# A mixture-of-experts convolution layer: its first steps laid out by hand, its last chunk finished in halves

## The chip, the cores and the metric

The kernel runs on one core of one Trainium2 chip. The metric is the time of one execution on the device in microseconds, less is better. Before the change it is 1771.41 us, the median of three runs (1771.06 to 1773.02).

## What is computed

x has 16 images of 256 channels and 64x64 pixels, in float32. The first 128 channels go through a shared path, the other 128 through two of four experts, which a router chooses for each image. Both results meet in a 1x1 convolution, and x is added.

```
x_s, x_d = x[:, :128], x[:, 128:]
h = silu(dwconv3(x_s, sw_dw) * sbn1_s + sbn1_b)
out_s = silu(conv1x1(h, sw_pw) * sbn2_s + sbn2_b)
g = silu(mean(x_d, (2, 3)) @ rw1.T + rb1)
probs = softmax(g @ rw2.T + rb2); top two of four -> gate
expert e: h = silu(conv1x1(x_d, we) * s1 + b1)          # 128 -> 256 channels
          h = silu(dwconv3(h, wd) * s2 + b2)
          eout = conv1x1(h, wp) * s3 + b3 + x_d          # 256 -> 128
out_d = sum over e of gate[e] * eout[e]
out = conv1x1(concat(out_s, out_d), pw) * bn_s + bn_b + x
```

## The kernel before

An image is cut into four chunks of 16 rows (1024 pixels), so there are 64 steps, one chunk each. The two chosen experts have 512 middle channels, which are four blocks of 128. Blocks 0 and 1 have their 3x3 depthwise convolution on VectorE: nine taps, each one instruction over the chunk, summed in the PSUM tensors acc0 and acc1 (block 0's centre tap is ScalarE's, line 640). Block 2 has it on ScalarE (products, line 630) and GpSimd (sums, line 446). Block 3 and the shared path have it on TensorE as small matmuls over data that DMAs put into slots (h_slot, x_slot; line 851), whose results go through ScalarE in four parts and through DMAs into channel order ("unshuffle", line 361).

For a step TensorE runs four expands (line 837, ScalarE drains them at 603 and 609), the two slot convolutions conv and sconv, the projection proj (line 903, sixteen records; VectorE drains it in two halves into out_d, line 778), the shared 1x1 convolution spw (line 875, ScalarE drains it into out_s, line 679), and two final products, m = 0 and 1 (line 915, VectorE adds bias and x in place, line 791; SP stores, lines 401 and 403). All these use two PSUM tensors mm0 and mm1 in turn: plan_psum numbers the groups in TensorE's order, and a group waits until the one two places ahead of it is drained.

Each engine has an order written out by hand (PE_ORDER and so on, lines 88 to 110) of operations with a lag; step k runs each for chunk k + lag where that exists. The first steps are the same lists with the absent chunks left out. Engines are in order; so is SP, which issues all DMAs, and a waiting load holds the ones behind it.

The router of an image needs the sums of x_d over all its chunks. ScalarE makes them from copies of x_d in x_sum, a tensor of two slots; the load of chunk k waits for sum k - 2. TensorE multiplies them (router, line 924, logit, line 933), VectorE compares, GpSimd does some thirty tiny instructions (route; part 12 writes idx, line 499), then SP reads idx and loads the weights of both experts into sel0 and sel1 (line 391), 333 and 593 KB, counted on one semaphore. Expands wait for it. The static weights, stat, are SP's first load, 744.5 KB; the setup on VectorE and TensorE (lines 812, 961) needs them, and the router stands behind it on TensorE. Then six x_sum loads stand ahead of the first x_d load.

In the last step proj(63) comes ahead of spw(63), and both finals and two whole stores follow.

## Time and profile before

| | us |
|---|---|
| median of three runs | 1771.41 |
| profiled execution | 1772.22 |
| its span | 1770.40 |
| TensorE busy (97% of the span) | 1716.8 |
| VectorE busy (89%) | 1570.5 |
| ScalarE busy (89%) | 1568.1 |
| GpSimd busy (74%) | 1309.7 |

The page gives each engine's busy time over the whole span. Since stages differ, the table of stretches, which gives the same by stretch with TensorE's granted clock (1.00 is 2.4 GHz, 0.5 is 1.2 GHz), and the timelines say more. The DMA queue moves 389 MB and is busy for 68.6% of the span.

### The profile page before, as it was taken

To read this page: it belongs to the slowest core of one execution; us is meant where nothing else is said; L and a number is where in the kernel's file an instruction comes from. 1 tells how busy PE (TensorE), PEld (TensorE's weight loads), DVE (VectorE), ACT (ScalarE), POOL (GpSimd) and SP (SyncE) were. 2 spreads that over 40 slices of the span, in tenths; PEclk is the share of its full clock that TensorE was granted. 3 is DMA by queue.
4 is the path that set the end of the run, shared out by engine and by line. 5 is a ranking of instruction groups with operands and counts; after the bars stand their busy time and mean duration, and the time that the engine had idled before them with its cause. 6 is when DMAs were issued, how large, how long until landed. Compare 5 with 4: busy or idle time off the path is not lost.

```text
span 1770.4 us, 33482 instructions
## 1 busy us (share of the span) xinstructions
PE 1716.8 (97%) x11684; PEld 781.5 (44%) x11684; DVE 1570.5 (89%) x1460; ACT 1568.1 (89%) x1890; POOL 1309.7 (74%) x1028
## 2 busy tenths in 40 slices
PE   3799999999999999999999999999999999999997
PEld 1344444444444444444444444444444444444443
DVE  1799989999999999999989899999989989899995
ACT  4999999989999999989999999999999999888972
POOL 1878777777777778777777777778777787777772
PEclk9999999999999999999999999999999999999999
DMA  6756867767676776867667676776767668666552
GB/s 212 237 202 205 251 222 232 228 224 233 222 240 222 238 226 213 252 216 243 221 220 242 219 241 217 243 223 218 243 221 241 221 216 245 199 222 203 186 179 107
DMA packets 207672, 391.47 MB, mean 221 GB/s; under 512 B 23056, under 2 KB 154128, under 8 KB 199312
## 3 DMA queue, kind: packets, MB, share of 16 engines
q1 hardware_dynamic: 207504, 389.32, 68.6%
q8 instruction: 94, 1.54, 0.3%
q14 instruction: 74, 0.61, 0.1%
HBM read 185.80 MB, written 67.11 MB: 143 GB/s over the span
## 4 chain that ended last, share of the span: by engine, by line
PE 93%; DVE 2%; ACT 2%; issue 1%; DMA 1%; POOL 0%; SPq 0%; DVEq 0%; ACTq 0%; POOLq 0%
PE mm L915 25%; PE mm L903 25%; PE mm L837 24%; PE mm L851 13%; PE mm L875 6%; DVE acc L765 2%; DMA x_sum<-x 1%; ACT prod L630 1%; ACT h L603 0%; DMA sel<-experts 0%; PE mm L933 0%; PE mm L924 0%; ACT h L653 0%; DVE x_d L791 0%; ACT x_sum L572 0%
## 5 line engine op out<-in xcount | busy, mean ns | idle before, releaser
L446 POOL TENSOR_TENSOR part_sum<-part_sum,prod 128x1008 f32<-128x1008 f32 (+3 forms) x512 | 1191.0, 2326 | 384.9 <-ACT prod L630 359.4
L765 DVE SCALAR_TENSOR_TENSOR acc<-h,sel,acc 128x1008 f32<-128x1008 f32 (+3 forms) x1024 | 1248.4, 1259 | 17.0 <-ACT h L603 7.0
L630 ACT ACTIVATE prod<-h,sel 128x1008 f32<-128x1008 f32 (+3 forms) x512 | 569.2, 1126 | 0.0
L837 PE MATMUL mm<-x_d,sel 128*128 128x512 f32 x1024 | 485.4, 598 | 21.0 <-DMA sel<-experts 11.8
L903 PE MATMUL mm<-h,proj_w 128*128 128x512 f32 x1024 | 458.2, 600 | 4.1 <-ACT h L653 3.0
L837 PEld LDWEIGHTS mm<-x_d,sel 128*128 128x128 f32 x1024 | 195.7, 192 | 268.4 <-issue 211.9
L603 ACT ACTIVATE h<-mm,sel 128x1024 f32<-128x1024 f32 x192 | 231.0, 1203 | 84.0 <-PE mm L837 83.9
L903 PEld LDWEIGHTS mm<-h,proj_w 128*128 128x128 f32 x1024 | 189.8, 190 | 235.4 <-issue 232.8
L915 PE MATMUL mm<-out_s,pw_s 128*128 128x512 f32 x512 | 248.2, 607 | 6.6 <-ACT out_s L679 4.2
L915 PE MATMUL mm<-out_d,pw_s 128*128 128x512 f32 x512 | 241.4, 594 | 0.0
L653 ACT ACTIVATE h<-acc,sel 128x1024 f32<-128x1024 f32 x128 | 153.9, 1202 | 13.9 <-DVE acc L765 13.9
L915 PEld LDWEIGHTS mm<-out_d,pw_s 128*128 128x128 f32 x512 | 97.7, 191 | 123.5 <-issue 123.5
L791 DVE SCALAR_TENSOR_TENSOR x_d<-mm,fbias,x_d 128x1024 f32<-128x1024 f32 x64 | 82.2, 1284 | 78.8 <-PE mm L915 78.8
L915 PEld LDWEIGHTS mm<-out_s,pw_s 128*128 128x128 f32 x512 | 91.8, 189 | 126.2 <-issue 64.8
L662 ACT ACTIVATE conv_out<-mm,sel 128x256 f32<-128x256 f32 x256 | 142.8, 558 | 0.0
L851 PE MATMUL mm<-h_slot,sel 64*32 64x256 f32 x4096 | 125.3, 379 | 1.1 <-ACT sconv_out L670 1.1
L851 PE MATMUL mm<-x_slot,stat 64*32 64x256 f32 x4096 | 125.4, 379 | 0.3 <-ACT h L603 0.2
L670 ACT ACTIVATE sconv_out<-mm,stat 128x256 f32<-128x256 f32 x256 | 123.2, 567 | 0.0
L875 PE MATMUL mm<-h2s,stat 128*128 128x512 f32 x256 | 120.3, 592 | 0.0
L609 ACT ACTIVATE h_rows<-mm,sel 128x512 f32<-128x512 f32 x128 | 93.6, 783 | 26.0 <-PE mm L837 26.0
L679 ACT ACTIVATE out_s<-mm,stat 128x1024 f32<-128x1024 f32 x64 | 77.2, 1206 | 44.3 <-PE mm L875 44.3
L756 DVE TENSOR_SCALAR acc<-h,sel 128x1024 f32<-128x1024 f32 x64 | 82.4, 1287 | 33.1 <-ACT h L653 17.8
(65 smaller groups left out, 867.0 us busy)
## 6 DMA issues: line engine op xcount, KB each, us to landing
x_slot<-xs SPq DMA_DIRECT2D x64, 1056.0 KB, 5.6
h_slot<-h_rows SPq DMA_DIRECT2D x512, 132.0 KB, 2.6
x_sum<-x SPq DMA_DIRECT2D x64, 512.0 KB, 6.8
x_d<-x SPq DMA_DIRECT2D x64, 512.0 KB, 4.3
h<-conv_out SPq DMA_DIRECT2D x256, 128.0 KB, 2.5
h2s<-sconv_out SPq DMA_DIRECT2D x256, 128.0 KB, 2.0
x_res<-x SPq DMA_DIRECT2D x64, 512.0 KB, 3.8
out<-x_res SPq DMA_DIRECT2D x64, 512.0 KB, 3.0
```

The lines of the kernel that those rows point to most:

```text
L446: nc.gpsimd.tensor_tensor(total, total, prod[:, (n - 1) % PRODS, rows, x0:x1], ALU.add).then_inc(pool_add, 1)
L603: nc.scalar.activation(h[:, b, ROWS * c:ROWS * (c + 1), :].rearrange("p y w -> p (y w)"), src, ACT.Silu, bias=bias, scale=scale).then_inc( ...
L630: nc.scalar.activation(dst[:, r0 - ROWS * c:r1 - ROWS * c, x0:x1], h[:, POOL_BLOCK, r0 + dy:r1 + dy, x0 + dx:x1 + dx], ACT.Copy, scale=wei ...
L653: nc.scalar.activation(h2[:, b, :], src.rearrange("p y w -> p (y w)"), ACT.Silu, bias=weights(par, b // 2, X_B2 + b % 2), scale=weights(pa ...
L662: nc.scalar.activation(conv_out[:, j, :], mm[plan[("conv", k)][0]][:, QUARTER * j:QUARTER * (j + 1)], ACT.Silu, bias=weights(par, 1, X_TB ...
L670: nc.scalar.activation(sconv_out[:, j, :], mm[plan[("sconv", k)][0]][:, QUARTER * j:QUARTER * (j + 1)], ACT.Silu, bias=stat[:, S_TB + j:S_ ...
L765: nc.vector.scalar_tensor_tensor(dst, src, w, dst, ALU.mult, ALU.add).then_inc(dve_tap[b], 1)
L837: mmul = nc.tensor.matmul(ps[:, HALF * n:HALF * (n + 1)], weights(par, b // 2, X_EXP + P * (b % 2), P), x_d[:, par, ROWS * c + ROWS // 2 * ...
L851: mmul = nc.tensor.matmul(ps[32 * gc:32 * (gc + 1), at:at + QUARTER], w[rows, 32 * (2 * g + d):32 * (2 * g + d + 1)], slots[rows, g, :, d: ...
L875: mmul = nc.tensor.matmul(columns(ps[:, HALF * o:HALF * (o + 1)]), stat[:, S_SPW:S_SPW + P], natural(h2s[:], o), start=True, stop=True)
L903: mmul = nc.tensor.matmul(dst, proj_w[:, par, b // 2, P * (b % 2):P * (b % 2 + 1)], src, start=(b == 0), stop=(b == BLOCKS - 1))
L915: mmul = nc.tensor.matmul(ps[:, HALF * n:HALF * (n + 1)], pw_s[:, half, P * m:P * (m + 1)], src[:, HALF * n:HALF * (n + 1)], start=(half = ...
```

## The change

It has two parts. The first steps of each engine, and of SP, are written out as lists (PE_FIRST and so on), up to about chunk 3; program() runs such a list and then the old order without what the list has done. In these, the x_d chunks of image 0 are loaded first, stat after them, and the sums of image 0 are made from x_d, so that its four x_sum loads are gone. The experts' weights come in two requests with a semaphore each, in the first image slot 1 first. The tap or product that first reads the next chunk's rows (number 6, BELOW) waits for them, where number 1 (or product 0) did. VectorE's memset of hid comes ahead of that of h_rows, and ScalarE's table load waits for it alone.

The second part is the last chunk. spw(63) comes ahead of proj(63). The final products go into acc0 and acc1, which the taps have left, out_s's share first: m = 1 ahead of the projection, m = 0 between its halves. The projection goes by halves of rows rather than by odd and even rows, with block 0 last, and each half is finished, output and stored by itself: four outputs of 512 columns and four stores. The diff, cut to what matters here (each engine's loop now runs program() over its list, as TensorE's at the end):

```diff
+LAST = STEPS - 1
...
+BELOW = 6
 PRODS = 3
+EARLY = 1
+LAST_BLOCKS = (1, 3, 2, 0)
...
-            ("fetch", 8), ("load_sum", 11), ("store", 1, -2), ("fill_slots", 3), ("load_xd", 6))
+            ("fetch", 0, 8), ("fetch", 1, 8), ("load_sum", 11), ("store", 1, -2), ("fill_slots", 3),
+            ("load_xd", 6))
...
+PE_FIRST = (("router", 3), ("logit", 3), ("router", 7), ("expand", 2, 0), ("expand", 3, 0), ("expand", 1, 0),
+            ("expand", 0, 0), ("expand", 2, 1), ("expand", 3, 1), ("expand", 2, 2), ("expand", 1, 1),
+            ("expand", 0, 1), ("expand", 3, 2), ("expand", 0, 2), ("expand", 2, 3), ("expand", 3, 3),
+            ("expand", 1, 2), ("conv", 0), ("sconv", 0), ("logit", 7), ("expand", 1, 3), ("expand", 0, 3),
+            ("proj", 0), ("spw", 0), ("conv", 1), ("final", 0, 0), ("final", 1, 0), ("sconv", 1), ("proj", 1),
+            ("expand", 1, 4), ("expand", 2, 4), ("expand", 3, 4), ("expand", 0, 4), ("expand", 3, 5), ("sconv", 2),
+            ("spw", 1), ("conv", 2), ("final", 0, 1))
+ACT_FIRST = (("sum", 0), ("sum", 1), ("sum", 2), ("sum", 3), ("hidden", 3), ("sum", 4), ("sum", 5), ("sum", 6),
+             ("silu", 3), ("sum", 7), ("hidden", 7), ("expand", 2, 0), ("prod", 0, 0), ("expand", 3, 0),
+             ("prod", 1, 0), ("expand", 1, 0), ("prod", 2, 0), ("expand", 0, 0), ("prod", 3, 0), ("expand", 2, 1),
+             ("expand", 3, 1), ("prod", 4, 0), ("center", 0, 0), ("expand", 2, 2), ("prod", 5, 0),
+             ("expand", 1, 1), ("prod", 6, 0), ("expand", 0, 1), ("prod", 7, 0), ("expand", 3, 2), ("prod", 8, 0),
+             ("expand", 0, 2), ("expert", 1, 0), ("expand", 2, 3), ("expand", 3, 3), ("prod", 0, 1),
+             ("expand", 1, 2), ("sum", 8), ("conv", 0, 0), ("prod", 1, 1), ("conv", 1, 0), ("shared_hidden", 0, 0),
+             ("conv", 2, 0), ("shared_hidden", 1, 0), ("conv", 3, 0), ("shared_hidden", 2, 0), ("sum", 9),
+             ("shared_hidden", 3, 0), ("prod", 2, 1), ("expert", 0, 0), ("expert", 2, 0), ("expand", 1, 3),
+             ("prod", 3, 1), ("center", 0, 1), ("prod", 4, 1), ("expand", 0, 3), ("prod", 5, 1), ("silu", 7),
+             ("prod", 6, 1), ("sum", 10), ("prod", 7, 1), ("shared_out", 0), ("prod", 8, 1), ("conv", 0, 1),
+             ("conv", 1, 1), ("conv", 2, 1), ("conv", 3, 1), ("prod", 0, 2), ("expert", 1, 1), ("expert", 0, 1),
+             ("prod", 1, 2), ("expert", 2, 1), ("center", 0, 2), ("shared_hidden", 0, 1), ("prod", 2, 2),
+             ("shared_hidden", 1, 1), ("prod", 3, 2), ("prod", 4, 2), ("shared_hidden", 2, 1), ("prod", 5, 2),
+             ("shared_hidden", 3, 1), ("sum", 11), ("prod", 6, 2), ("expand", 1, 4), ("prod", 7, 2),
+             ("expand", 2, 4), ("expand", 3, 4), ("prod", 8, 2), ("expand", 0, 4), ("prod", 0, 3),
+             ("expand", 3, 5), ("shared_hidden", 0, 2), ("shared_hidden", 1, 2), ("shared_hidden", 2, 2),
+             ("shared_hidden", 3, 2), ("shared_out", 1), ("prod", 1, 3), ("conv", 0, 2), ("expert", 1, 2),
+             ("conv", 1, 2), ("conv", 2, 2), ("conv", 3, 2), ("prod", 2, 3), ("expert", 0, 2),
+             ("shared_hidden", 0, 3), ("shared_hidden", 1, 3), ("shared_hidden", 2, 3), ("prod", 3, 3),
+             ("shared_hidden", 3, 3), ("expert", 2, 2))
...
+DVE_FIRST = (("compare", 3), ("invert", 0, 3), ("tap", 1, 0, 0), ("tap", 1, 1, 0), ("tap", 1, 2, 0),
+             ("tap", 1, 3, 0), ("tap", 1, 4, 0), ("tap", 1, 5, 0), ("tap", 0, 1, 0), ("tap", 0, 2, 0),
+             ("tap", 0, 3, 0), ("tap", 1, 6, 0), ("tap", 0, 4, 0), ("tap", 1, 7, 0), ("tap", 1, 8, 0),
+             ("tap", 0, 5, 0), ("invert", 1, 3), ("tap", 0, 6, 0), ("tap", 1, 0, 1), ("tap", 1, 1, 1),
...
+POOL_FIRST = (("route", 0, 3), ("route", 1, 3), ("route", 2, 3), ("route", 3, 3), ("route", 4, 3), ("route", 5, 3),
...
+SP_FIRST = (("load_xd", 0), ("load_xd", 1), ("load_xd", 2), ("load_xd", 3), ("load_stat", 0), ("load_sum", 4),
+            ("load_sum", 5), ("load_xd", 6), ("load_sum", 6), ("load_sum", 7), ("fetch", 1, 3), ("load_res", 0),
+            ("fetch", 0, 3), ("load_res", 1), ("load_slots", 0), ("load_xd", 5), ("load_sum", 8), ("load_xd", 4),
+            ("fill_slots", 0), ("load_xd", 7), ("load_sum", 9), ("load_sum", 10), ("load_slots", 1),
+            ("unshuffle_conv", 0), ("unshuffle_sconv", 0), ("fill_slots", 1), ("load_sum", 11), ("fetch", 1, 7),
+            ("fetch", 0, 7), ("unshuffle_conv", 1), ("store", 0, 0), ("store", 1, 0), ("load_slots", 2),
...
+ROUTER = ("router", "logit", "hidden", "silu", "compare", "invert", "route", "fetch")
...
+def program(first, order):
+    yield from first
+    done, lags = set(first), [item[-1] for item in order]
+    for k in range(-max(lags), STEPS - min(lags)):
+        for *name, lag in order:
+            c = k + lag
+            if not 0 <= c < STEPS or (*name, c) in done or name[0] in ROUTER and not last_chunk(c):
+                continue
+            if (*name, c) in ENDING:
+                continue
+            if (*name, c) == ("proj", LAST):
+                yield ("spw", LAST)
+            if name[0] not in AHEAD or not guest(name[0], c):
+                yield (*name, c)
+ENDING = {("spw", LAST), *((name, m, LAST) for name in ("final", "store") for m in range(2))}
...
-        sel_in = [sem(f"sel_in{p}") for p in range(2)]
+        sel_in = [[sem(f"sel_in{p}{s}") for s in range(K)] for p in range(2)]
...
             def load_sum(k):
+                if k < CHUNKS:
+                    return
                 c = k % CHUNKS
...
-            def fetch_experts(k):
+            def fetch_expert(k, s):
                 i_static = k // CHUNKS
                 par = i_static % 2
                 sp.wait_ge(pool_route, N_POOL * i_static + POOL_IDX)
@@ -386,11 +481,9 @@
                 if i_static >= 2:
                     sp.wait_ge(pe_proj, 2 * CHUNKS * (i_static - 1))
                     sp.sem_inc(sp_passed, 1)
-                for s in range(K):
-                    e = sp.value_load(idx[0:1, s:s + 1], min_val=0, max_val=E - 1)
-                    sp.dma_start((sel0, sel1)[s][:, par, :],
-                                 experts[s][bass.ds(e, 1), :, :].rearrange("a p l -> (a p) l")
-                                 ).then_inc(sel_in[par], 16)
+                e = sp.value_load(idx[0:1, s:s + 1], min_val=0, max_val=E - 1)
+                sp.dma_start((sel0, sel1)[s][:, par, :],
+                             experts[s][bass.ds(e, 1), :, :].rearrange("a p l -> (a p) l")).then_inc(sel_in[par][s], 16)
...
+            def store_last(n, half, m):
+                c, par, r = LAST % CHUNKS, (LAST // CHUNKS) % 2, ROWS // 2 * half
+                sp.wait_ge(dve_out[m], LAST + 1 + n)
+                sp.sem_inc(sp_passed, 1)
+                dst = out[LAST // CHUNKS, P * m:P * (m + 1), ROWS * c + r:ROWS * c + r + ROWS // 2, :]
+                if m == 0:
+                    sp.dma_start(dst, x_res[:, LAST % 2, r:r + ROWS // 2, :]).then_inc(st_s[LAST % 2], 16)
+                else:
+                    sp.dma_start(dst, x_d[:, par, ROWS * c + r:ROWS * c + r + ROWS // 2, :]).then_inc(st_d[par][c], 16)
+            for name, *arg, k in program(SP_FIRST, SP_ORDER):
+                if name == "load_stat":
+                    sp.dma_start(stat[:], shared).then_inc(stat_in, 16)
+                if name == "load_xd":
+                    load_xd(k)
...
+            for n, half in enumerate((1, 0)):
+                for m in range(2):
+                    store_last(n, half, m)
             for s in range(2):
-                sp.wait_ge(st_s[s], 16 * STEPS // 2)
+                sp.wait_ge(st_s[s], 16 * (STEPS // 2 + (s == LAST % 2)))
                 for c in range(CHUNKS):
-                    sp.wait_ge(st_d[s][c], 16 * B // 2)
+                    sp.wait_ge(st_d[s][c], 16 * (B // 2 + (s == (B - 1) % 2 and c == LAST % CHUNKS)))
...
             def sum_x(k):
-                act.wait_ge(xsum_in[k % 2], per_two(k))
-                if k >= CHUNKS:
+                src = x_sum[:, k % 2]
+                if k < CHUNKS:
+                    src = x_d[:, 0, ROWS * k:ROWS * (k + 1), :].rearrange("p y w -> p (y w)")
+                    act.wait_ge(xd_in[0][k], 16)
+                else:
+                    act.wait_ge(xsum_in[k % 2], per_two(k - CHUNKS))
                     act.wait_ge(pe_router, k // CHUNKS)
                 if k >= 1:
                     act.wait_ge(act_sum, k)
-                nc.scalar.activation(x_sum[:, k % 2], x_sum[:, k % 2], ACT.Copy,
+                nc.scalar.activation(x_sum[:, k % 2], src, ACT.Copy,
                                      accum_out=xsum[:, k % CHUNKS:k % CHUNKS + 1]).then_inc(act_sum, 1)
...
-                    later = k + 1 if c < CHUNKS - 1 else k
-                    act.wait_ge(act_h[POOL_BLOCK], later + 1)
+                    act.wait_ge(act_h[POOL_BLOCK], k + 1)
...
+                    if n == BELOW and c < CHUNKS - 1:
+                        act.wait_ge(act_h[POOL_BLOCK], k + 2)
...
-            act.wait_ge(stat_in, 16)
             act.wait_ge(setup, 1)
-            nc.scalar.activation(warm[:], stat[:, 0:1], ACT.Silu).then_inc(act_warm, 1)
-            run(ACT_ORDER, step)
+            nc.scalar.activation(warm[:], hid[:], ACT.Silu).then_inc(act_warm, 1)
...
-                if t == 1:
-                    later = k + 1 if c < CHUNKS - 1 else k
-                    dve.wait_ge(act_h[b], later + 1)
+                if t == BELOW and c < CHUNKS - 1:
+                    dve.wait_ge(act_h[b], k + 2)
...
+                if k == LAST:
+                    rows = slice(ROWS * c + ROWS // 2 * half, ROWS * c + ROWS // 2 * (half + 1))
+                    nc.vector.scalar_tensor_tensor(out_d[:, HALF * half:HALF * (half + 1)].rearrange("p (m w) -> p m w", w=W),
+                                                   x_d[:, par, rows, :], gate_sum[:, par, :], src,
+                                                   ALU.mult, ALU.add).then_inc(dve_outd, 1)
+                    return
...
+            def output_last(n, half, m):
+                c, par, r = LAST % CHUNKS, (LAST // CHUNKS) % 2, ROWS // 2 * half
+                dve.wait_ge(pe_final[m], LAST + 1 + n)
+                if m == 0:
+                    dve.wait_ge(xres_in[LAST % 2], per_two(LAST))
+                    place = x_res[:, LAST % 2, r:r + ROWS // 2, :]
+                else:
+                    dve.wait_ge(dve_outd, 2 * (LAST + 1))
+                    place = x_d[:, par, ROWS * c + r:ROWS * c + r + ROWS // 2, :]
+                nc.vector.scalar_tensor_tensor(place, acc[m][:, r:r + ROWS // 2, :], fbias[:, par, m:m + 1], place,
+                                               ALU.add, ALU.add).then_inc(dve_out[m], 1)
+            nc.vector.memset(hid[:], 1.0).then_inc(setup, 1)
             nc.vector.memset(h_rows[:], 0.0).then_inc(pads_zero, 1)
-            nc.vector.memset(hid[:], 1.0).then_inc(setup, 1)
...
-                pe.wait_ge(sel_in[par], 16 * K * (k // PAIR + 1))
+                pe.wait_ge(sel_in[par][b // 2], 16 * (k // PAIR + 1))
...
+            def final_last(m, half=None):
+                ps = acc[m][:].rearrange("p y w -> p (y w)")
+                if half is None:
+                    pe.wait_ge(act_h2[m], LAST + 1)
+                    pe.wait_ge(act_outs, LAST + 1)
+                    for n in range(2):
+                        nc.tensor.matmul(ps[:, HALF * n:HALF * (n + 1)], pw_s[:, 0, P * m:P * (m + 1)],
+                                         out_s[:, HALF * n:HALF * (n + 1)], start=True, stop=False)
+                else:
+                    pe.wait_ge(dve_outd, 2 * LAST + 2 - half)
+                    cols = slice(HALF * half, HALF * (half + 1))
+                    nc.tensor.matmul(ps[:, cols], pw_s[:, 1, P * m:P * (m + 1)], out_d[:, cols],
+                                     start=False, stop=True).then_inc(pe_final[m], 1)
+            def proj_last():
+                k, par = LAST, (LAST // CHUNKS) % 2
+                ps = mm[plan[("proj", k)][0]]
+                pe.wait_ge(*drained(("proj", k)))
+                final_last(EARLY)
+                for half in (1, 0):
+                    cols = slice(HALF * half, HALF * (half + 1))
+                    for n, b in enumerate(LAST_BLOCKS):
+                        if b != PE_BLOCK:
+                            pe.wait_ge(act_h2[b], k + 1)
+                            mmul = nc.tensor.matmul(ps[:, cols], proj_w[:, par, b // 2, P * (b % 2):P * (b % 2 + 1)],
+                                                    h2[:, b, cols], start=(n == 0), stop=(n == BLOCKS - 1))
+                            continue
+                        pe.wait_ge(h2n_in, 16 * PARTS * (k + 1))
+                        for o in range(2):
+                            src = natural(h2[:, b], o)[:, :, PAIRS // 2 * half:PAIRS // 2 * (half + 1), :]
+                            dst = ps[:, cols].rearrange("p (m o x q) -> p o q m x", o=2, q=2, x=CPAIRS)[:, o]
+                            nc.tensor.matmul(dst, proj_w[:, par, b // 2, P * (b % 2):P * (b % 2 + 1)], src,
+                                             start=False, stop=False)
+                    mmul.then_inc(pe_proj, 1)
+                    if half == 1:
+                        final_last(1 - EARLY)
+                for half in (1, 0):
+                    for m in range(2):
+                        final_last(m, half)
...
+            for name, *arg, k in program(PE_FIRST, PE_ORDER):
+                if name == "proj" and k == LAST:
+                    proj_last()
+                elif name == "proj":
+                    proj(k)
```

## Rows read from the trace of the kernel before

**Rows 1.** table of stretches: length, engines' busy us (x count), granted clock, DMA share, GB/s
```profile
28.60:79.30 50.70, 39.00 (x322) 17.74 (x322) 29.04 (x30) 45.57 (x59) 31.62 (x30) 0.93 0.69 234
...
185.86:212.34 26.48, 26.48 (x188) 11.99 (x180) 24.63 (x24) 24.54 (x30) 19.44 (x13) 1.00 0.83 254
```

**Rows 2.** TensorE's timeline: start, length, operation, count, idle time and releaser
```profile
28.66 12.95 PE L837 MATMUL mm<-x_d,sel 128*128 128x512 f32 x24 [11.80 <-DMA sel<-experts]
...
61.45 8.22 PE L837 MATMUL mm<-x_d,sel 128*128 128x512 f32 x12 [5.51 <-ACT conv_out L662]
...
79.31 7.13 PE L903 MATMUL mm<-h,proj_w 128*128 128x512 f32 x16 [1.16 <-ACT h L603]
...
105.80 7.13 PE L903 MATMUL mm<-h,proj_w 128*128 128x512 f32 x16
...
123.17 1.96 PE L851 MATMUL mm<-x_slot,stat 64*32 64x256 f32 x64
```

**Rows 3.** chain that ended last, in order of time, its first part: start, length, what
```profile
1.66 6.54 DMA x_sum<-x
...
9.46 4.82 DMA x_sum<-x
...
15.51 0.39 PE mm L924 x8
...
21.07 0.20 POOL idx L499
...
22.33 0.36 SPq L391
...
23.46 5.07 DMA sel<-experts
```

**Rows 4.** timeline of all engines, the setup
```profile
5.34 0.69 DVE L812 TENSOR_TENSOR pw_s<-stat 128x512 f32<-128x512 f32 x1
...
6.17 0.98 PE L961 MATMUL mm<-stat,pw_s 128*128 128x4 f32 x4 [6.17 <-DVE pw_s L812]
```

**Rows 5.** ScalarE's timeline ahead of the first projection
```profile
32.45 1.46 ACT L609 ACTIVATE h_rows<-mm,sel 128x512 f32<-128x512 f32 x2 [1.45 <-PE mm L837]
...
66.37 1.20 ACT L653 ACTIVATE h<-acc,sel 128x1024 f32<-128x1024 f32 x1
...
67.47 1.13 ACT L630 ACTIVATE prod<-h,sel 128x1008 f32<-128x1008 f32 x1
...
68.49 1.20 ACT L603 ACTIVATE h<-mm,sel 128x1024 f32<-128x1024 f32 x1
...
71.66 1.45 ACT L609 ACTIVATE h_rows<-mm,sel 128x512 f32<-128x512 f32 x2
...
72.98 1.24 ACT L653 ACTIVATE h<-part_sum,sel 128x1024 f32<-128x1024 f32 x1
...
74.11 1.94 ACT L670 ACTIVATE sconv_out<-mm,stat 128x256 f32<-128x256 f32 x4
```

**Rows 6.** chain that ended last, its last part
```profile
1744.45 1.21 ACT h L653
...
1745.80 8.80 PE mm L903 x16
...
1764.85 1.28 DVE x_d L791
```

**Rows 7.** timeline of all engines, the last chunks
```profile
1744.32 1.28 DVE L791 SCALAR_TENSOR_TENSOR x_d<-mm,fbias,x_d 128x1024 f32<-128x1024 f32 x1
```

**Rows 8.** table of stretches around idle times of TensorE
```profile
60.60:67.40 6.80, 5.95 (x8) 2.56 (x9) 6.63 (x6) 6.12 (x9) 6.50 (x6) 0.52 0.83 262
...
1718.30:1723.70 5.40, 5.40 (x16) 2.10 (x24) 4.61 (x5) 1.89 (x4) 3.38 (x2) 0.68 0.49 194
...
1745.80:1750.20 4.40, 4.40 (x7) 1.84 (x8) 0.00 (x0) 0.00 (x0) 0.00 (x0) 0.61 0.02 4
```

**Rows 9.** DMA issues of the last 4.4 us: KB each, median us to landing
```profile
out<-x_d SPq DMA_DIRECT2D x1, 512.0 KB, 3.7
```

217 lines of the change are left out of this document (109 added, 108 removed).

## The prediction

> **What bounds the kernel now.** I read the table of stretches first. In a middle step TensorE is busy for 26.48 of 26.48 us, while VectorE has 24.63, ScalarE 24.54 and GpSimd 19.44 [rows 1]. TensorE's timeline shows the same from the first projection on: proj(0) starts at 79.31, proj(1) at 105.80, sconv(3) at 123.17, with no idle time between [rows 2]. So between about 79 us and the last chunks the time is the count of matmuls, and the change does not alter that count. What it can win are TensorE's idle times and half-clock times at the two ends. At the front they are large: in 28.60 to 79.30 TensorE has 39.00 of 50.70 us [rows 1], part of that at half clock, and its first expand starts only at 28.66, after 11.80 us of idle time [rows 2]. The back is taken up in part 3.
>
> **Part 1, up to the first expand.** The chain of waits [rows 3] tells what set 28.66. Chunk sums 2 and 3 of the first image wait for their own DMAs, one after the other, because x_sum has two slots and each load waits for an earlier sum (DMA part 9.46 to 14.28). The router starts at 15.51, idx is ready 5.76 us later (21.27), the first expert load is issued at 22.33, 1.06 later, and the last lands at 28.53.
> After the change the sums read x_d, whose four loads have no slot to wait for, but stat is now fifth in the queue. Before, 1.81 MB (stat and two x_sum) took from the first issue, 0.75, to 8.20 [rows 3]. Now 2.10 MB of x_d (0.29 more) are there at about 9.1, and stat (0.76 MB by its shape) later. At 1.05 MB over the old 1.81 and the 335 GB/s that those transfers kept once started (an estimate from 1.81 MB in some 5.4 of the 7.45 us), stat lands at 11.3. From the start of pw_s, at stat's landing, to the end of the bias matmuls is 1.81 us (5.34 to 7.15, [rows 4]); so the router starts at 13.1, not 15.5: now it is stat that comes last, the fourth sum being done at 10.4. Then 5.76 to idx (18.9) and 1.06 to the issue (19.9). Both earlier loads that SP must pass, sums 6 and 7, wait for ScalarE's sums 4 and 5; I place those at 15 and 16, ahead of idx, so they hide. If they did not, each would cost up to the 4.82 of an x_sum load. The slot-1 load is fetched first and alone: 5.07 is its row, with slot 0 (0.34 MB, about 1.1 us) in front of it; 4.0 to 5.1, I take 4.6. First expand: 24.6, a gain of 4.1.
>
> **Part 2, from the first expand to proj(0).** ScalarE paces this stretch, as its rows run nearly back to back [rows 5]. The first result reached it 3.8 us after the first expand started (28.66 [rows 2], 32.45 [rows 5]; the matmuls between were at half rate, 24 in 12.95 us where the middle has 16 in 7.13), so it starts at 28.4. What the new list puts ahead of proj(0), that is up to ("expand", 1, 3), which frees the bank: 11 expands at 1.09, 4 of block 3 at 1.32, 12 products at 1.03, one centre at 1.03, 3 expert outputs at 1.10, 2 sums at about 1.04, and 8 conv and shared parts at 0.47. The pitches are start-to-start from [rows 5] (centre and sum have the products' pitch; the parts are the four in 1.94). Sum 39.5. I add 1.0 for waits (before, ScalarE was idle 5.1 of the 50.70 us [rows 1], but it met TensorE too early more often). So proj(0) starts at 69.0, against 79.31. Old and new lists have issued nearly the same TensorE work by sconv(3): from proj(0) the old needed 43.86 us [rows 2], the new list has 2 proj, 2 spw-sized, 3 final, 5 expands and 4 slot convs, also 43.8. Walking ScalarE's list past it, conv parts (2) drain sconv(3)'s bank 0.8 us after TensorE could have used it. Sconv(3) at 113.7 instead of 123.17: **head gain 9.5**. VectorE must have block 1's eight taps of chunk 0 after the first, at 1.2 each and after six more of its own, ready for expert 1; by hand that is 1 us early. GpSimd's adds for chunk 1 end about level with expert 2. The waits moved to tap and product 6 (BELOW) are what allow taps to start one expand earlier; they add no instruction. After the list the fixed order takes over. ScalarE then is some 0.6 us later against TensorE than before; its idle time of 1.9 us a step [rows 1] takes that up.
>
> **Part 3, the end.** VectorE's last tap lets ScalarE start expert 0 at 1744.45 in both. Before: proj from 1745.80, 8.80 long, then spw, the shared output and the eight final matmuls, output 1.28 from 1764.85, then 4.3 to the end at 1770.40 [rows 6]. Now spw comes ahead of proj, two out_s products of block 1 and three of four projection blocks need not wait for block 0. But ScalarE runs expert 0 first and the shared output behind it, so out_s is there at 1744.45 + 1.10 + 1.21 = 1746.8, and final_last(1), which waits for it, stands ahead of every projection matmul. (The other wait there, VectorE's output of chunk 62, ends earlier, at 1745.60 [rows 7].) So TensorE's 15.45 us of remaining work less spw's 1.72 runs from 1746.9: 13.73 to 1760.6 at full clock. Then half an output, 0.75, instead of 1.28, and a half store: 0.26 MB less, about 0.7 of the 4.3, so 3.6. End 1765.1 at full clock, a gain of 5.3.
> The clock: after the wait ending at 1745.80 the mean granted clock was 0.61 for 4.40 us, mostly the lower of its two levels, 1.2 GHz, and proj took 8.80 rather than the 7.13 of the middle [rows 2, 6, 8]; in 1718.30 to 1723.70, after a shorter wait, it was 0.68 [rows 8]. TensorE will stand idle here from 1744.5 to 1746.9, much like before those two, so I take the 1.7 again. **Tail gain 3.6.**
> The Trainium skill (TensorE: Matmul & The Clock Gate, What's actually happening) says the half rate is the default and activity releases it; by that rule the loss after a gap is certain, and the rows of both tail gaps agree. The halved stores are against the Trainium skill's rule (DMA: Bandwidth & Descriptors, Bandwidth) of batching to 1 MiB; with its fit of 2.0 us plus bytes over 436 GB/s, an estimate from that page, a half store lands 0.6 us sooner, not later, and only the last one counts. The row here, one whole store in 3.7 us [rows 9], has no half-sized partner.
>
> **Sum.** 9.5 + 3.6 = 13.1. The profiled execution took 1772.22 (span 1770.40), so 1759.1; against the median 1771.41 it is 1758.3.
>
> **Rivals.**
> (a) Half clock in the head too. Between sconv(0), ending near 59, and expand(1,3) near 64, TensorE has only the logit matmul, since the bank waits for the conv parts. An idle time of 5.51 us before [rows 2] was followed by a granted clock of 0.52 over 6.80 us [rows 8]. Up to 3.4 us are lost, of which proj(0)'s wait for ScalarE hides some 1.4: 2.0, giving 1760.3. Against it: such a gap here is cut in two by the logits.
> (b) Late start: the expert load queues behind the sum loads, slots and x_d, or sconv(3)'s slots land late. 5 us in all: 1763.3.
> (c) The tail keeps full clock, and the 1.0 of waits is not there: 15.8, 1755.6.
> (d) Slower: the lists leave the engines in another phase, and TensorE stops being dense in the middle. It must lose 13.1 + 3.5 us over the 60 steps that follow, 0.28 a step. The place would be the banks that ScalarE drains; it decides once ScalarE's or VectorE's lag regrows each step, and for that their 24.5 busy would have to become over 26.5. Nothing makes their instructions longer; at 0.35 a step it would be 1779.
> (e) The head does not do what it says: ScalarE's total to proj(0) stays, so only the router's start counts and is then waited away, and the tail's gap eats its gain: under 3 us, 1769.
>
> **How the numbers follow.** Forecast 0.55, (a) 0.18, (b) 0.12, (c) 0.08, (d) 0.04, (e) 0.03. A measurement tells 0.2%, 3.5 us, from nothing: faster 0.93, same 0.03, slower 0.04. The range takes in (a), (b) and (c) and the bounds of the expert load, the clock and the waits: best 11.5 + 5.5 = 17, worst 5 + 2 = 7, so 1754 to 1764.5. (d), (e) and a rest of (b), under 2 in 10, are left out.
>
> **What would show it.** In the new trace: router near 13.1, first expand near 24.6, proj(0) near 69, sconv(3) near 113.7, no TensorE wait in the middle; from expert 0's start to the span's end 22 us instead of 25.95, with a low clock in its first 4 us. A first expand past 27, or a TensorE idle time in most steps after 120, would make it wrong.

## The result, and the profile after

The changed kernel takes 1759.12 us (median, 1757.72 to 1760.00) against 1771.24 (1770.66 to 1773.02) before: a ratio of 0.993, 95% interval 0.992 to 0.994. The forecast was 1758.3, its range 1754.0 to 1764.5. The profiled execution took 1758.92, its span 1757.1, where before had 1772.22 and 1770.40.

TensorE's timeline of the kernel after, up to sconv(3) (start, length, operation, count, idle time ahead of it and what ended it); it answers to [rows 2] and, for the router, [rows 3]:

```profile
11.49 0.99 PE L1097 MATMUL mm<-stat,pw_s 128*128 128x4 f32 x4 [11.49 <-DVE pw_s L913]
12.41 0.37 PE L1081 MATMUL mm<-xsum,stat 128*16 128x1 f32 x8
...
25.39 6.97 PE L951 MATMUL mm<-x_d,sel 128*128 128x512 f32 x12 [2.38 <-DMA sel<-experts]
...
62.75 0.58 PE L1090 MATMUL mm<-stat,hid 17*128 17x4 f32 x2 [2.67 <-ACT conv_out L767]
64.70 6.08 PE L951 MATMUL mm<-x_d,sel 128*128 128x512 f32 x8 [1.37 <-ACT sconv_out L775]
70.62 7.03 PE L1017 MATMUL mm<-h,proj_w 128*128 128x512 f32 x16
...
90.14 7.13 PE L1017 MATMUL mm<-h,proj_w 128*128 128x512 f32 x16
...
108.47 1.98 PE L989 MATMUL mm<-h2s,stat 128*128 128x512 f32 x4 [0.33 <-ACT h_rows L713]
...
115.90 1.96 PE L965 MATMUL mm<-x_slot,stat 64*32 64x256 f32 x64
```

The first expand starts at 25.39 instead of 28.66, proj(0) at 70.62 instead of 79.31, sconv(3) at 115.90 instead of 123.17. So the head gives 7.3 us, not the 9.5 of the forecast. In the middle of this profile nothing changed; TensorE's waits in 60 to 1700 us (the table of waits: total, times, longest) are three, all ahead of 109 us:

```profile
PE mm L1090 <- ACT conv_out L767: 2.7, 1, 2.7
PE mm L951 <- ACT sconv_out L775: 1.4, 1, 1.4
PE mm L989 <- ACT h_rows L713: 0.3, 1, 0.3
```

The end, in the chain that ended last (start, length, what), which answers to [rows 6]:

```profile
1737.35 0.04 ACT h L758
...
1739.79 1.95 PE acc L1029 x4
...
1750.34 3.45 PE acc L1034 x8
...
1753.81 0.75 DVE x_d L907
```

Expert 0 of the last chunk starts at 1737.35 rather than 1744.45, and from there to the span's end it takes 19.75 us instead of 25.95: the tail gives 6.2, not 3.6. The time between sconv(3) and expert 0 is 0.17 us longer than before. 7.3 + 6.2 - 0.2 = 13.3, which is the difference of the spans. The sum came out because two misses, 2.2 too much at the head and 2.6 too little at the tail, cancelled: that part of the agreement is luck. The experiments are about these two.

The granted clock around the two gaps (table of stretches: length, busy us of TensorE, its weight loads, VectorE, ScalarE, GpSimd, then clock, DMA share, GB/s):

```profile
62.75:64.70 1.95, 0.58 (x2) 0.49 (x2) 1.84 (x2) 1.95 (x5) 1.26 (x3) 0.50 0.84 251
64.70:70.70 6.00, 6.00 (x9) 2.62 (x10) 3.05 (x8) 5.38 (x6) 4.53 (x12) 0.60 0.85 264
...
1739.80:1743.00 3.20, 3.20 (x9) 1.72 (x10) 0.00 (x0) 0.00 (x0) 0.00 (x0) 1.00 0.41 161
```

After a wait of 2.67 us in the head the clock was at its lower level; after one of 2.36 us ahead of the last chunk's projection it was at full. The forecast had this the other way round.

### The profile page after: what moved, and what is told of

Its sections match the earlier page's. It is cut to its first block, busy times and chain, and to the rows that moved or that the text cites. A ratio compares the mean times of both kernels' runs of the same rounds, so it can differ in the third digit from the quotient of the medians.

```text
span 1757.1 us, 33551 instructions
## 1 busy us (share of the span) xinstructions
PE 1715.9 (98%) x11688; PEld 781.8 (44%) x11688; DVE 1572.4 (89%) x1462; ACT 1567.3 (89%) x1890; POOL 1308.3 (74%) x1028
## 4 chain that ended last, share of the span: by engine, by line
PE 93%; DVE 2%; ACT 2%; issue 1%; DMA 1%; POOL 0%; SPq 0%; ACTq 0%; DVEq 0%; POOLq 0%
PE mm L1072 25%; PE mm L1017 25%; PE mm L951 24%; PE mm L965 13%; PE mm L989 6%; DVE acc L863 2%; ACT h L707 1%; ACT prod L735 1%; DMA stat<-shared 0%; ACT h_rows L713 0%; DMA sel<-experts 0%; PE mm L1048 0%; PE mm L1090 0%; PE mm L1081 0%; DVE x_res L895 0%
## 5 line engine op out<-in xcount | busy, mean ns | idle before, releaser
L1017 PE MATMUL mm<-h,proj_w 128*128 128x512 f32 x1008 | 449.3, 599 | 0.0
L1072 PE MATMUL mm<-out_d,pw_s 128*128 128x512 f32 x504 | 237.0, 593 | 0.0
```

Of the source, the lines that this page charges most:

```text
L1017: mmul = nc.tensor.matmul(dst, proj_w[:, par, b // 2, P * (b % 2):P * (b % 2 + 1)], src, start=(b == 0), stop=(b == BLOCKS - 1))
L1072: mmul = nc.tensor.matmul(ps[:, HALF * n:HALF * (n + 1)], pw_s[:, half, P * m:P * (m + 1)], src[:, HALF * n:HALF * (n + 1)], start=(half = ...
```

## Experiments

Every kernel was timed beside the one before on the same chip, where that took 1771.30 to 1772.03 (medians). Each has one profile, of one of its executions. Most variants differ from the changed kernel by less than the 95% intervals can tell, so what they teach is mostly in the rows, and a row that differs between two variants counts only where copies of the same code agree on it.

### Do the parts add up?

e1_head_only keeps the lists and puts the old last chunk back (proj, spw, two finals, two whole stores):

```diff
-ENDING = {("spw", LAST), *((name, m, LAST) for name in ("final", "store") for m in range(2))}
+ENDING = set()
-                if name == "proj" and k == LAST:
-                    proj_last()
-                elif name == "proj":
+                if name == "proj":
```

> The changed kernel with its lists and its early sums, but the last chunk as before (spw behind proj, products in mm, two whole stores). Theory A, the two ends are separate and add up: sconv(3) stays at 115.9 us in its trace, the end takes its 25.95 us from expert 0's start, and the gain over the kernel before is 7.1 to 7.4 us, give or take 1 for the clock in the last gap. Rival B, the ends are not separate (the lists also change how the last steps run): a gain of 5 or less, or of 9 or more.

e2_tail_only is the converse: all five lists empty (SP's but for stat's load), the sums from x_sum again, the old waits at tap 1 and product 0, and the new last chunk.

```diff
-PE_FIRST = (("router", 3), ("logit", 3), ("router", 7), ("expand", 2, 0), ("expand", 3, 0), ("expand", 1, 0),
...
+PE_FIRST = ()
...
-                if t == BELOW and c < CHUNKS - 1:
-                    dve.wait_ge(act_h[b], k + 2)
+                if t == 1:
+                    later = k + 1 if c < CHUNKS - 1 else k
+                    dve.wait_ge(act_h[b], later + 1)
```

> The kernel before with the new end alone; the experts' weights still come in two requests, in the order 0, 1, and all waits are the old ones. Theory A: first expand at 28.7 and proj(0) at 79.3 as before, gain 6.2 us. The gap ahead of the last products was 3.0 us before and is 2.4 now; theory C, that the shorter gap keeps TensorE's clock: no granted clock under 1.00 after it in this trace either. Rival D, it was chance: here the clock falls after it, the products take 1.7 us more and the gain is 4.5 us.

e1 took 1765.82 (ratio 0.9968, 0.9956 to 0.9980), 6.0 us less than before; e2 1765.12 (0.9964, 0.9950 to 0.9977), 6.7 less. 12.7 together, and the whole change gave 12.1 in its own comparison and 12.6 in e9: the parts add up, and each lies on the path by itself. One thing in e1's trace was not as expected: sconv(3) is at 117.18 and not at 115.9. Its conv(1) started 1.68 us late; the paragraph on h_slot, below, comes back to that.

e2 also shows the tail's clock. TensorE's timeline of e2 at its last wait:

```profile
1747.22 3.65 PE L956 MATMUL acc<-out_s,pw_s 128*128 128x512 f32 x4 [2.35 <-ACT out_s L709]
```

The stretch behind it, in the table of stretches of e2:

```profile
1747.20:1750.70 3.50, 3.48 (x4) 1.45 (x5) 0.00 (x0) 0.00 (x0) 0.00 (x0) 0.51 0.37 149
```

It is the same wait as in the full change (2.35 and 2.36 us), ended by the same instruction, and here the four products took 3.65 us instead of 1.95: the 1.7 of the forecast, to the tenth. From expert 0 to the end e2's profiled execution needed 21.5 us, 1.8 more than the change's; it was also its slowest (1768.05, against a lowest of 1764.42). So the forecast's mechanism exists, and in the profile after it did not happen. It is the exception here: in the seven profiles with the same products behind this wait and the lists (after and e4 to e9, waits of 2.35 to 2.69 us) they took 1.95 or 1.96 us.

### What holds the head: the low clock, the bank, the expert load

Between sconv(0) and expand(1,3) TensorE waits for ScalarE to drain eight conv and shared parts, which the list mixes with a product and a sum. e4_drain_first puts the parts ahead of those:

```diff
-             ("expand", 1, 2), ("sum", 8), ("conv", 0, 0), ("prod", 1, 1), ("conv", 1, 0), ("shared_hidden", 0, 0),
-             ("conv", 2, 0), ("shared_hidden", 1, 0), ("conv", 3, 0), ("shared_hidden", 2, 0), ("sum", 9),
-             ("shared_hidden", 3, 0), ("prod", 2, 1),
+             ("expand", 1, 2), ("sum", 8), ("conv", 0, 0), ("conv", 1, 0), ("conv", 2, 0), ("conv", 3, 0),
+             ("shared_hidden", 0, 0), ("shared_hidden", 1, 0), ("shared_hidden", 2, 0), ("shared_hidden", 3, 0),
+             ("prod", 1, 1), ("sum", 9), ("prod", 2, 1),
```

> The changed kernel with one stretch of ScalarE's list in another order: the four conv and then the four shared parts of chunk 0 directly behind sum 8, product 1 and sum 9 of chunk 1 after them. Theory E, the half clock between sconv(0) and proj(0) cost 2 us: TensorE's wait from 60.1 to 64.7 shrinks to some 2.5 us, the clock stays at 1.00, expand(1,3) and expand(0,3) take 3.6 us instead of 6.1, proj(0) starts at about 69 instead of 70.6 and the time falls by 1.5 to 1.8 us. Rival F, ScalarE alone sets proj(0), whatever the clock does: its list is as long as before, proj(0) stays within 0.3 us of 70.6 and so does the time.

It took 1760.27 (0.9932, 0.9918 to 0.9946), which cannot be told from the changed kernel, and did not test what it was made for: a new wait came in. TensorE's timeline of e4:

```profile
62.72 2.86 PE L951 MATMUL mm<-x_d,sel 128*128 128x512 f32 x4 [1.44 <-ACT sconv_out L775]
67.92 3.78 PE L951 MATMUL mm<-x_d,sel 128*128 128x512 f32 x4 [2.34 <-DVE zed L832]
```

And VectorE's:

```profile
67.48 0.17 DVE L829 TENSOR_TENSOR equal<-mm,logit 128x16 f32<-128x16 f32 x1 [2.48 <-POOL proj_w L562]
```

expand(1,3) is 2 us earlier, as meant, though its four matmuls took 2.86 us and not the 1.98 of full clock: the shorter waits did not keep the clock here. And the logits of the second image share a bank with expand(0,3); VectorE frees it with compare(7), which by its semaphore waits for all of the first image's routes. The last of these, 30 and 31 (they write proj_w), stood on GpSimd behind add(1,1), which now started later. e5_drains_logit is e4 with compare(7) two taps earlier and routes 30 and 31 ahead of add(1,1):

```diff
-             ("tap", 1, 5, 1), ("tap", 1, 6, 1), ("compare", 7), ("tap", 1, 7, 1), ("tap", 1, 8, 1),
+             ("compare", 7), ("tap", 1, 5, 1), ("tap", 1, 6, 1), ("tap", 1, 7, 1), ("tap", 1, 8, 1),
...
-              ("route", 26, 3), ("route", 27, 3), ("route", 28, 3), ("route", 29, 3), ("add", 1, 1),
-              ("route", 30, 3), ("route", 31, 3), ("route", 0, 7), ("route", 1, 7), ("route", 2, 7),
+              ("route", 26, 3), ("route", 27, 3), ("route", 28, 3), ("route", 29, 3), ("route", 30, 3),
+              ("route", 31, 3), ("add", 1, 1), ("route", 0, 7), ("route", 1, 7), ("route", 2, 7),
```

> As e4_drain_first (ScalarE drains conv and shared parts of chunk 0 first), and also VectorE's compare(7) two taps earlier and GpSimd's routes 30 and 31 of image 0 ahead of its first add of chunk 1, since in e4 expand(0,3) waited 2.34 us for that compare and the compare for those routes. Theory E (half clock before proj(0) cost 2 us): no idle time of TensorE over 1.5 us between sconv(0) and proj(0), granted clock 1.00, proj(0) at 68.9, a gain of 1.7 us over the changed kernel. Rival F: the clock stays up but ScalarE holds proj(0) at 70 or later, gain under 0.5. Rival G: proj(0) comes early, but the slots of conv(1), which a DMA filled just in time, are then late and TensorE waits there instead, gain under 0.5.

1757.93 us (0.9921, 0.9908 to 0.9935), 1.2 below the changed kernel's 1759.12 by the medians; but the intervals overlap (the changed kernel's is 0.992 to 0.994), so the rows must tell. TensorE's timeline of e5:

```profile
61.00 0.38 PE L1090 MATMUL mm<-stat,hid 17*128 17x4 f32 x2 [0.74 <-ACT conv_out L767]
62.82 3.70 PE L951 MATMUL mm<-x_d,sel 128*128 128x512 f32 x8 [1.45 <-ACT sconv_out L775]
69.23 7.13 PE L1017 MATMUL mm<-h,proj_w 128*128 128x512 f32 x16 [2.70 <-ACT h L707]
...
78.62 1.96 PE L965 MATMUL mm<-h_slot,sel 64*32 64x256 f32 x64 [0.55 <-DMA h_slot<-h_rows]
```

The two expands take 3.70 us instead of 6.08, and now proj(0) waits 2.70 us for ScalarE and starts at 69.23, 0.2 behind the forecast's 69.0. ScalarE's own rows, at its draining of expand(1,3), say how much the clock had cost. In the kernel after:

```profile
68.52 1.20 ACT L707 ACTIVATE h<-mm,sel 128x1024 f32<-128x1024 f32 x1 [0.62 <-PE mm L951]
```

And in e5:

```profile
67.91 1.26 ACT L707 ACTIVATE h<-mm,sel 128x1024 f32<-128x1024 f32 x1
```

After: ScalarE stood idle for 0.62 us for the slow matmuls, and then the second expand kept TensorE until 70.78 anyway. At full clock ScalarE would have set the start: 67.9 + 1.3 = 69.2. So the low clock cost 1.4 us at proj(0). At sconv(3) only 0.65 of it is left (115.25 against 115.90), mostly because conv(1) now waits 0.55 for h_slot.

e6_fetch_pair issues the second expert request right behind the first, the load of x_res behind both:

```diff
-            ("fetch", 1, 3), ("load_res", 0), ("fetch", 0, 3), ("load_res", 1),
+            ("fetch", 1, 3), ("fetch", 0, 3), ("load_res", 0), ("load_res", 1),
```

> The changed kernel with the two expert loads of image 0 next to each other on SP, the loads of x_res behind both. The slot-1 load took 6.0 us to land, where I took 4.6. Theory H, it shares the DMA engines with the x_res load issued 0.4 us behind it: it lands in under 5.2 us, first expand 0.8 us earlier, time 0.5 to 0.9 less. Rival I, its time is its own (a load by a register's address, before its first byte): 6.0 us again, no change in time.

1757.45 us (0.9916, 0.9901 to 0.9931). The chain's link from the request to the landing, in the kernel after:

```profile
19.20 6.05 DMA sel<-experts
```

And in e6:

```profile
19.48 5.25 DMA sel<-experts
```

Between these two profiles the load differs by 0.8 us, as theory H of the expectation says. The other profiles do not bear it out. e3 has the changed kernel's order, with x_res between the two requests; the link in its chain:

```profile
19.16 5.19 DMA sel<-experts
```

And e10, described below, has e6's order:

```profile
19.59 5.70 DMA sel<-experts
```

With x_res between, the load took 6.05, 6.15, 5.19, 5.92, 5.67, 5.83 and 5.94 us (after, e1, e3, e4, e5, e8, e9); with the pair 5.25, 5.70 and 5.84 (e6, e10, e11). The means are 5.8 and 5.6, and the spread inside one order is 1.0. So it is not shown that the x_res load costs anything, and e6's time, which by its interval cannot be told from the changed kernel's, does not show it either. What is shown is that none of the ten landed in the forecast's 4.6.

e6's profiled execution (1759.96) is its slowest. There the two expands took 6.56 us, so that proj(0) started at 70.81 although the first expand started 0.5 earlier than after's, and TensorE waited three times for h_slot behind 120 us, 0.7 in all.

e7_stat_first puts stat ahead of the four x_d loads:

```diff
-SP_FIRST = (("load_xd", 0), ("load_xd", 1), ("load_xd", 2), ("load_xd", 3), ("load_stat", 0),
+SP_FIRST = (("load_stat", 0), ("load_xd", 0), ("load_xd", 1), ("load_xd", 2), ("load_xd", 3),
```

> The changed kernel with stat loaded ahead of the four x_d chunks, not behind them. Theory: stat (landed at 10.6) was last for the router, at 12.4; now chunk 3 of x_d is last, landed at 10.6, its sum takes 1.16, router at 11.9, and all up to the first expand moves by 0.5 us; time 0.5 less. Rival: sum 3 and the later x_sum loads are late by the same and nothing moves.

1760.98 us (0.9941, 0.9926 to 0.9957). All four of its times are above all six of the changed kernel's in the first comparison, though the intervals overlap: probably less gained than by the change itself. The chain of e7:

```profile
10.60 0.02 issue
10.62 1.16 ACT x_sum L676 x2
...
11.85 5.96 DMA x_sum<-x
17.81 0.02 issue
17.84 1.16 ACT x_sum L676 x2
...
20.48 6.75 DMA sel<-experts
```

The logit matmuls did start 0.6 us earlier (12.63 against 13.22), but the chunk sums started later, so the loads for sums 6 and 7, which stand on SP ahead of the expert request, waited for sums 4 and 5. The request went out at 20.48 instead of 19.20, the first expand started at 27.36. The forecast had named this price ("up to the 4.82 of an x_sum load") and placed sum 5 ahead of idx; in the kernel after that holds by 1.2 us (SP issues the two loads between 15.26 and 16.97, and idx is ready at 18.2), here it did not.

### What the end is worth

e3_blocks_first puts three projection blocks, which wait for nothing new, ahead of the shared output's first products:

```diff
-                final_last(EARLY)
                 for half in (1, 0):
                     for n, b in enumerate(LAST_BLOCKS):
+                        if half == 1 and n == 3:
+                            final_last(EARLY)
```

> The changed kernel, but in the last chunk the three projection products that wait for nothing of ScalarE's come first and the out_s products of acc1 behind them, just ahead of block 0. Theory: TensorE's wait of 2.36 us for out_s becomes one of about 1.1 for VectorE's output of chunk 62 (ends at 1738.50, TensorE's spw at 1737.4), everything behind moves up by 1.2 us, and the span by 1.2. Rival: block 0 or out_s is late instead and nothing moves, 0 us.

Its timeline has the wait cut from 2.36 to 1.12 us, ended no longer by ScalarE but by VectorE's output of chunk 62:

```profile
1739.68 1.13 PE L1049 MATMUL mm<-h,proj_w 128*128 128x512 f32 x2 [1.12 <-DVE x_d L895]
```

From expert 0's start to the end it needs 18.6 us, 1.1 less, as the theory had it. The time is 1758.84 (0.9927, 0.9913 to 0.9940), which is not distinguishable from the change's. In the profiled execution the head was 1.4 later at sconv(3) (117.27; expands 6.76 long, and conv(1) 1.22 late), which took the gain back.

e8_whole_stores keeps everything else and stores the last chunk in two whole requests:

```diff
-            for n, half in enumerate((1, 0)):
-                for m in range(2):
-                    store_last(n, half, m)
+            for m in range(2):
+                store_last(1, 0, m)
```

> The changed kernel with two whole stores behind its four half outputs, in place of four half stores. From VectorE's last output to the end took 2.5 us with half stores, 4.3 before with a whole one; I had forecast 3.6. Theory: the last store's size is all of it, so 4.3 again, and the span ends 1.8 us later. Rival: the old store was slow for another reason (three other stores just ahead of it), and it ends 0.7 us later, what 0.26 MB take at 390 GB/s.

1759.87 us (0.9928, 0.9913 to 0.9943), which by itself cannot be told from the change. The trace can: from the end of the last output to the end of the span it has 3.67 us (1756.03 to 1759.7), the change 2.54 (1754.56 to 1757.1), and the nine other profiles with half stores 2.55 to 2.63. The last stores in the tables of DMA issues (KB each, median us from issue to landing), in the kernel after:

```profile
out<-x_d SPq DMA_DIRECT2D x1, 256.0 KB, 2.0
```

And in e8:

```profile
out<-x_d SPq DMA_DIRECT2D x1, 512.0 KB, 3.1
```

Halving the last store is worth 1.1 us, between the 1.8 of e8's theory and the 0.7 of its rival. The kernel before had 4.27 us there with a whole store [rows 9]; e1, with that same ending, had 3.66. So 0.6 of the 4.27 is spread between executions, and the forecast's step, 4.3 - 0.7, took it for fixed.

### All of it, and whether the clock is chance

e9_after_again is the changed kernel once more, beside the last two; e10_combined is e5, e6 and e3 together.

> The changed kernel itself, on the same chip as the two runs that follow, so that they are compared with it directly. Every account says 1759.1 us, within 1. What it can add is on the low clock: in the changed kernel's first profile the head lost about 2 us to it and the last wait of 2.36 us none. If both come from what TensorE waited for, they repeat (expand(1,3) and expand(0,3) over 5 us long together, proj of the last chunk at full rate). If the clock after a wait of 2.4 us is left to chance, one of them can differ here.

> All edits that won time in a trace of their own, together: the eight bank-draining parts of ScalarE first (with the second image's compare and GpSimd's routes 30 and 31 in time), the two expert loads issued one behind the other, and the projection blocks that need not wait ahead of the shared output's products of the last chunk. If the head's misses are the low clock (1.4 us at proj(0)) and the load's landing (0.5 to 0.8), and the tail's wait is worth 1.1, and all lie on the path: 1759.1 - 0.7 (what is left of the clock at sconv(3)) - 0.6 - 1.1 = 1756.7. If the wait at conv(1) for h_slot's DMA takes back all that is won in the head, as one part of it did before, only the tail's 1.1 remains: 1757.5 to 1758.

e9: 1758.73 us (1756.74 to 1761.98; ratio 0.9933, 0.9920 to 0.9947). e10: 1757.08 (1756.61 to 1757.32; 0.9918, 0.9904 to 0.9931). All of e10's times are under 1757.4, and of the changed kernel's only its fastest is. But the two intervals overlap, so the 1.65 us between the medians are likely and not proved, and e6's ratio (0.9916) cannot be told from e10's. e10 expected 1756.7, or 1757.5 to 1758 if h_slot took back the head's gain; it came out between. By its median e10 is the fastest kernel here.

Now the clock: the same kernel and the same wait in two executions. TensorE's timeline of the kernel after at a wait of 2.51 us for VectorE's output:

```profile
1711.15 3.63 PE L1072 MATMUL mm<-out_s,pw_s 128*128 128x512 f32 x4 [2.51 <-DVE x_res L895]
```

The stretch behind it, in its table of stretches:

```profile
1711.20:1714.80 3.60, 3.60 (x5) 1.52 (x6) 3.60 (x4) 1.12 (x3) 3.35 (x2) 0.53 0.73 291
```

The same place in e9's timeline of TensorE:

```profile
1711.19 1.98 PE L1072 MATMUL mm<-out_s,pw_s 128*128 128x512 f32 x4 [2.51 <-DVE x_res L895]
```

And in e9's table of stretches:

```profile
1711.20:1714.80 3.60, 3.60 (x8) 1.43 (x8) 3.60 (x4) 1.16 (x3) 3.40 (x2) 1.00 0.73 291
```

The wait is equal to the hundredth, the granted clock is 0.53 in one and 1.00 in the other, the four matmuls take 3.63 and 1.98 us. Whether the clock falls after such a wait is not fixed by the kernel's schedule. At this place the eleven profiles with the new lists all have a wait of 2.50 to 2.52 us; the four matmuls behind it took 3.45 to 3.63 in after, e1, e3, e6 and e8, 1.98 or 1.99 in e4, e5, e7, e9 and e10, and 2.48 in e11.

Nor was this fall free. sconv(3) starts at 115.90 in after and at 115.93 in e9, but TensorE's last restart, at 1739.79 in after, comes here in e9:

```profile
1738.93 1.96 PE L1029 MATMUL acc<-out_s,pw_s 128*128 128x512 f32 x4 [2.68 <-ACT out_s L784]
```

Up to 1711 us the two run alike (1711.15 and 1711.19), and behind the restarts too; the spans are 1757.1 and 1756.3. So these 0.86 us are what the low clock at 1711 us cost.

e10's expands show one thing that can make its times lie closer together. With ScalarE's parts first, the clock fell there too (0.68 over the 5.40 us), unlike in e5 (1.00), and it cost nothing (TensorE's timeline of e10):

```profile
62.91 5.40 PE L951 MATMUL mm<-x_d,sel 128*128 128x512 f32 x8 [1.45 <-ACT sconv_out L775]
69.31 7.13 PE L1017 MATMUL mm<-h,proj_w 128*128 128x512 f32 x16 [1.01 <-ACT h L707]
```

proj(0) starts 6.40 us after the first of the expands here and 6.41 in e5, where they were 1.70 us shorter: the wait for ScalarE absorbs the low clock. That this is why e10's five times spread so little is not shown: e11 has the same order of ScalarE, and its times spread over 5.0 us.

What else differs between executions is h_slot, the tensor that TensorE's conv reads and that eight DMA requests fill just in time. In after and e9 TensorE never waits for it. With the same lists, conv(1) waited 1.68 us in e1 and 1.22 in e3. The trace names no releaser there, but the slowest of the eight requests landed 6.6 and 8.3 us after its issue, against 4.8 in after, and in both that is about when conv(1) starts. Others waited in the steps behind the list: e6 0.7 in all, e7 0.9, e8 0.6, and e10 here (TensorE's timeline of e10):

```profile
203.57 1.96 PE L965 MATMUL mm<-h_slot,sel 64*32 64x256 f32 x64 [0.86 <-DMA h_slot<-h_rows]
```

The kernel before and e2 have no TensorE wait at all between 118 and 1700 us. So the new lists bring conv's data to the edge, at conv(1) and for some steps after it, and profiles with them carry between 0 and 2.2 us of such waits. Two single profiles can't be compared more finely than that without looking for them.

e11_slots_ahead is e10 with fill_slots(1) one place earlier on SP, to take back conv(1)'s half microsecond:

```diff
-             ("unshuffle_conv", 0), ("unshuffle_sconv", 0), ("fill_slots", 1),
+             ("unshuffle_conv", 0), ("fill_slots", 1), ("unshuffle_sconv", 0),
```

> The combined kernel, and on SP's list fill_slots(1) one step earlier, ahead of unshuffle_sconv(0). In the run with the bank drained first, conv(1) waited 0.55 us for h_slot's DMA, and its eight issues, 68.55 to 75.1, stood behind the four sconv copies (65.65 to 68.34). Moved, they are issued from about 65.5 to 72, and the sconv copies behind them land at about 75.5, still ahead of spw(0) at 76. If SP's issue of the slots is what gave back the head's gain: conv(1) has no wait for DMA, sconv(3) is 0.6 us earlier or more, 1756.0. Rival: spw(0) now waits for the sconv copies (over 76) and nothing is won or 0.5 is lost: 1757.

1759.22 us (0.9929, 0.9916 to 0.9943): it lost 2.1 by the medians; the intervals overlap, but all five of its times are above all five of e10's. conv(1) no longer waits, but two others do (TensorE's timeline of e11; this execution, 1762.48, is its slowest):

```profile
74.02 4.56 PE L1017 MATMUL mm<-h,proj_w 128*128 128x512 f32 x10 [1.64 <-DMA h<-conv_out]
79.76 1.95 PE L989 MATMUL mm<-h2s,stat 128*128 128x512 f32 x4 [1.19 <-DMA h2s<-sconv_out]
```

The second wait is the rival that was named. The first was not foreseen: the four conv copies are issued ahead of the slots in both kernels, yet land 8.2 us after their issue instead of e10's 6.9 (medians). That the slot requests, which now follow directly, slow them is likely and not shown by itself. Later, at 153 and 208 us, TensorE waits another 0.59 and 1.65 for h_slot, where e10's profile has one wait of 0.86.

## Why the prediction was right, step by step

- **Router and request.** Forecast 13.1, idx 18.9, request 19.9; measured 12.41, 18.2, 19.20. stat landed at 10.65 rather than 11.3. That stat, not the fourth sum, would come last was right.
- **Slot-1 load.** Forecast 4.6, measured 6.05, and 5.19 to 6.15 in the ten profiles with this request at the same place: the size was wrong, and the bound from above (5.07) too. The step took slot 0's traffic off the old row and forgot that the list puts a load of x_res between the two requests; but without that load it took 5.25 to 5.84, so the omission does not explain the miss, and its cause stays open. Net, first expand 25.39 against 24.6.
- **ScalarE's 39.5 + 1.0.** Its first result came at 28.96; by e5 its list reaches proj(0) at 69.2. That is 40.2 for 40.5. The term held, with some luck: the parts that the forecast lists add up to 39.8 and not to 39.5, so with the 1.0 for waits it should have read 40.8.
- **Low clock, rival (a).** It came true, at the place and at nearly the price it gave: 1.4 of the 2.0. The forecast argued that the logit matmuls cut the gap in two; a wait of 2.67 us stood ahead of them all the same. In every kernel with this list of ScalarE's the two expands took 5.12 to 6.76 us instead of 3.70, seven profiles of seven, so a chance of 0.18 was far too low.
- **proj(0) to sconv(3).** Forecast 44.7, measured 45.28, of which only 0.33 is idle and not 0.8. The groups between, by their starts in the timeline, are 13.84 for two proj, 3.72 for two spw, 10.69 for three finals, 9.07 for five expands and 7.63 for four slot convolutions, 44.95 together, where the forecast had counted 43.8. Its 43.8 is, to 0.1, what every four matmuls at 1.72 and every slot convolution at 1.89 add up to. The rows show where most of the rest is: a group of four next to a slot convolution takes 1.81 or 1.82 to the next start, before and after the change alike, which is 0.1 at each side, nine times here; a change between two other kinds costs nothing (83.01 to 84.72, 1.71). The five expands took 9.07 where they would need 8.7: the last two followed ScalarE's draining.
- **Tail, start.** From expert 0 to TensorE's restart, forecast 2.45, measured 2.44, ended by out_s as said. Matmuls 13.73, measured 14.02: the forecast counted 32 matmuls at their pitch, but the first four, behind the wait, took 1.79 to the next start instead of 1.72, and the last eight ran for 3.60 where their pitch gives 3.44. (The forecast's own parts end at 1765.0 and not at its 1765.1.)
- **Tail, clock.** 1.7 were taken and not lost; e2 lost them, the other seven profiles with this ending's wait for the shared output did not. The step took for certain what is left to chance, from two gaps that had both gone one way. The Trainium skill (TensorE: Matmul & The Clock Gate, What's actually happening) has the half rate as the default and activity releasing it, which does not say that every wait brings the half rate back, as the prediction read it. The pair after and e9 agrees that the clock can fall after a wait, and shows that it need not.
- **Tail, store.** 3.6 forecast, 2.54 measured. Of the miss 0.4 is the half store, which gained 1.1 (e8) and not 0.7, and 0.6 is that the old 4.27 was a long one: e1 and e8 have 3.66 and 3.67 with whole stores. The Trainium skill (DMA: Bandwidth & Descriptors, Anatomy of one DMA — SWDGE (gpsimd) path) gives 2.0 us plus bytes over 436 GB/s, for DMAs that GpSimd issues; taken for SP's stores too, that is an estimate of 2.6 us for a half and 3.2 for a whole. The rows have 2.0 and 3.1 to 3.7, so here a half gains more than the 0.6 of that fit.
- **Middle.** No wait in the profile after, as forecast; rivals (d) and (e) did not appear, and e1 alone (6.0 us) rules out (e). Part of (b), late slots, did appear in other profiles: 0.2 to 2.2 us of waits for h_slot behind the list in e1, e6, e7, e8, e10 and e11, and 0.5 to 1.7 at conv(1) in e1, e3, e5 and e10. From sconv(3) to expert 0, after is 0.17 longer than before and e9 0.7 shorter.

So the two ends and the path were right, the size of the head was 2.2 too large (the load, the clock ahead of proj(0), the matmul count) and that of the tail 2.6 too small (the clock and the store), and the sum agreed to 0.8 us by luck.

What is open: why the clock falls after one wait and not after its twin, and what sets the landing of the expert load and of h_slot. That the moved waits (BELOW) are needed was not tried apart: with the new lists the old waits would have ScalarE's product 0 wait for an expand that stands behind it in its own list.

## What to carry to other kernels

Give each term of a sum its own row in the trace after, even if the total is right: here a total within 1 us hid two misses of over 2. Before a difference between two traces is put down to an edit, read the same row in every other trace that shares the code: the 0.8 us between the expert loads of two kernels was no more than the spread of one. Where requests are moved in the list of a queue that works in order, look at what stands ahead of the critical one and waits for another engine: that cost 1.3 us in e7. A reordering that makes another engine the one waited for can absorb a low clock.
